# A transformer layer with FP4 weights: one of the five steps of a weight item's rounding moved from VectorE to GpSimd while the convolutions run

**Profiler page.** One profiled execution on the slowest core, in us unless ns is written; L12 is line 12 of the kernel. 1 busy time (PEld: TensorE's weight loads), 2 busy tenths in 40 slices (PEclk: granted clock), 3 DMA queues, 4 the chain that ended last, 5 costly groups with the idle time before them and its releaser, 6 DMA issues.

```text
span 1447.8 us, 20056 instructions; the slowest of 8 cores (1433.7 to 1447.8 us)
## 1 busy us (share of the span) xinstructions
PE 1314.3 (91%) x6152; PEld 593.7 (41%) x6152; DVE 1050.3 (73%) x1289; ACT 727.0 (50%) x1087; POOL 535.8 (37%) x488
## 2 busy tenths in 40 slices
PE   4899999998988979987988999889888899999996
PEld 2344444443433443322433444334333345554443
DVE  4599989999889946984888858998989637633211
ACT  3767667666666567874446754353543522222100
POOL 2123433423224323676233234554555412333300
PEclk9999999999999999999999999999999999999999
DMA  7969998867375786889985756479575499766643
GB/s 249 266 164 206 239 234 231 223 189 203 116 186 168 233 167 166 233 248 237 241 187 153 162 128 131 109 159 189 134 149 148 95 164 187 139 108 103 114 62 56
DMA packets 277800, 248.88 MB, mean 172 GB/s; under 512 B 229536, under 2 KB 229568, under 8 KB 277696
## 3 DMA queue, kind: packets, MB, share of 16 engines
q1 hardware_dynamic: 240672, 122.75, 42.1%
q0 software_dynamic: 33568, 116.47, 31.0%
q10 hardware_dynamic: 3456, 8.39, 1.9%
HBM read 128.01 MB, written 72.88 MB: 139 GB/s over the span
## 4 chain that ended last, share of the span: by engine, by line
PE 44%; DVE 24%; issue 14%; ACT 7%; DMA 7%; POOL 2%; DVEq 1%; ACTq 0%; SPq 0%; POOLq 0%
PE ps L1911 10%; PE ps L1861 9%; PE ps L1641 7%; PE ps L1676 6%; DVE scl L1298 5%; DVE val L1313 5%; PE ps L1880 3%; PE ps L1890 3%; DVE inv L1304 2%; DMA val<-w_gate 2%; POOL out L1494 2%; DVE val L1316 2%; DVE bnb L1229 2%; PE ps L1766 2%; DMA xb<-x_all 2%
## 5 line engine op out<-in xcount | busy, mean ns | idle before, releaser
L1494 POOL TENSOR_TENSOR out<-val,scl 128x1024 bf16<-128x1024 f32 x126 | 262.2, 2081 | 619.4 <-DVE val L1316 619.1
L1861 PE MATMUL ps<-rg,xqT 128*128 128x512 bf16 (+1 forms) x1536 | 320.1, 366 | 15.2 <-DVE val L1330 15.2
L1641 PE MATMUL ps<-wk,xT 128*128 128x512 bf16 x992 | 233.1, 381 | 9.8 <-ACT ksq L987 7.9
L1861 PEld LDWEIGHTS ps<-rg,xqT 128*128 128x128 bf16 x1536 | 150.5, 99 | 172.7 <-issue 25.7
L1017 ACT ACTIVATE mag<-val 128x1024 f32<-128x1024 f32 x126 | 132.5, 1052 | 160.7 <-DVE val L1306 160.5
L1676 PE MATMUL ps<-kphi,xn 128*128 128x512 bf16 x832 | 196.5, 384 | 8.2 <-DVE gsum L1267 8.2
L1313 DVE SCALAR_TENSOR_TENSOR val<-mag,val 128x1024 f32<-128x1024 f32 x126 | 170.1, 1350 | 40.7 <-ACT mag L1017 40.4
L1316 DVE SCALAR_TENSOR_TENSOR val<-mag,val 128x1024 f32<-128x1024 f32 x126 | 187.7, 1490 | 13.1
L1306 DVE TENSOR_TENSOR val<-val,inv 128x1024 f32<-128x1024 f32 x126 | 154.4, 1226 | 13.5 <-DVE inv L1304 0.5
L1298 DVE TENSOR_REDUCE scl<-val 128x64 f32<-128x1024 f32 x126 | 153.1, 1215 | 7.7 <-DMA val<-w_up 2.4
L1880 PE MATMUL ps<-x2T,c 128*128 128x512 bf16 x512 | 125.7, 403 | 34.5 <-ACT hdT L1197 34.5
(11 more groups left out here) (114 smaller groups left out, 1376.8 us busy)
## 6 DMA issues: line engine op xcount, KB each, us to landing
xb<-x_all SPq DMA_DIRECT2D x64, 512.0 KB, 6.0
val<-w_gate POOLq DMA_DIRECT2D x22, 512.0 KB, 6.6
val<-w_up POOLq DMA_DIRECT2D x22, 512.0 KB, 6.0
hqd<-out POOLq DMA_DIRECT2D x44, 256.0 KB, 3.2
val<-w_down POOLq DMA_DIRECT2D x22, 512.0 KB, 5.6
val<-x_all POOLq DMA_DIRECT2D x16, 512.0 KB, 5.8
x<-x_all SPq DMA_DIRECT2D x16, 512.0 KB, 5.0
y<-x POOLq DMA_DIRECT2D x16, 512.0 KB, 4.8
```

The source lines that it names most:

```text
L1494: engine.tensor_tensor(blk(out[sl][:]), blk(val[sl][:]), scl[sl][:].unsqueeze(2).broadcast_to([128, 64, QB]), ALU.mult).then_inc(G_out, 1)
L1641: mm = engine.matmul(B[k_bank(t, h)][:], xt[:, kc, i * 128:(i + 1) * 128], wk[kc][:, h * 512:(h + 1) * 512], start=kc == 0, stop=kc == 7)
L1861: mm = engine.matmul(bank[:, 0:w], xqT[t // 4][:, kc, (t % 4) * 128:(t % 4 + 1) * 128], ring[occ % 2][m][:, kc, 0:w], start=kc == 0, stop= ...
```

**Old kernel.**

| | us |
|---|---|
| median of 3 runs (1450.32 to 1454.76) | 1452.25 |
| profiled execution, its own time | 1449.44 |
| its span on the slowest core (cores: 1433.7 to 1447.8) | 1447.8 |
| TensorE busy | 1314.3 (91%) |
| VectorE busy | 1050.3 (73%) |
| ScalarE busy | 727.0 (50%) |
| GpSimd busy | 535.8 (37%) |
| product with the inverse scale, VectorE, L1306 x126 | 154.4, mean 1.226 |
| product with the scale, GpSimd, L1494 x126 | 262.2, mean 2.081 |

**Task.**

```python
def fp4_quant_dequant(x):               # blocks of 16 along the last dim
    scale = max(|xb|) / 6.0             # one per block
    scale = maximum(scale, 1e-12)
    xn = xb / scale
    idx = searchsorted(_MID, |xn|)
    return _GRID[idx] * sign(xn) * scale

def ffn(x, w_gate, w_up, w_down):       # 1024 -> 2816 -> 1024
    gate = q4(x) @ q4(w_gate).T
    y = q4(x) @ q4(w_up).T
    h = silu(gate) * y
    return q4(h) @ q4(w_down).T

xn = layernorm(x)
x = x + attn(xn, ...) + ffn(xn, w_gate, w_up, w_down)
# attn: linear attention (q, k through exp(-t*t/2)), projection, then
# conv1 (1024 -> 2048), gelu, conv2 (2048 -> 1024)
```

**Modification.** The product with the inverse scale (L1306) of the 27 weight items (2 g, 3 u, 22 d) whose beat comes after the first conv1 beat is made by GpSimd, at the end of the item's beat, behind what GpSimd finishes in that beat. All other items keep it on VectorE. ScalarE's magnitude waits for the engine that made the product. To have a semaphore for this, the three small loads that had `L_row` count on `L_cb`, and the thresholds on `L_cb` go up by 48; they stand for the same events.

```diff
 (plan)
+            it.on_pool = it.kind in 'gud' and (it.beat > last_front)
+            n_vu += not it.on_pool
+            n_gu += it.on_pool
+            it.scaled = n_gu if it.on_pool else n_vu
...
 (ScalarE, item_g)
-                ac.wait_ge(V_u, it.q)
+                if it.on_pool:
+                    ac.wait_ge(G_u, it.scaled)
+                else:
+                    ac.wait_ge(V_u, it.scaled)
...
 (VectorE, scale_blocks)
             engine.reciprocal(inv[sl][:], scl[sl][:]).then_inc(V_inv, 1)
+            if it.on_pool:
+                return
             ve.wait_ge(V_inv, it.q)
             engine.tensor_tensor(blk(val[sl][:]), blk(val[sl][:]),
                                  inv[sl][:].unsqueeze(2).broadcast_to([128, 64, QB]),
                                  ALU.mult).then_inc(V_u, 1)
...
 (GpSimd)
+        def scale_item(it):
+            sl = it.slot
+            gp.wait_ge(V_inv, it.q)
+            engine.tensor_tensor(blk(val[sl][:]), blk(val[sl][:]),
+                                 inv[sl][:].unsqueeze(2).broadcast_to([128, 64, QB]),
+                                 ALU.mult).then_inc(G_u, 1)
...
 (GpSimd, beat loop)
             for it in by_round[b]:
                 finish_item(it)
+            for it in by_beat[b]:
+                if it.quant and it.on_pool:
+                    scale_item(it)
```

More of the change, by code:

```diff
@@ L268, in build_nc @@
     by_mag = [[] for _ in range(NB + 2)]
-    n_quant = n_pool = n_gam = 0
+    n_quant = n_pool = n_gam = n_vu = n_gu = 0
     uses = [0] * NSLOT
@@ L357, in build_nc @@
     L_id = sem('l_ident')
-    L_row = sem('l_row')
     L_job = sems('l_job', NSLOT)
@@ L434, in build_nc @@
     G_yb = sem('g_yb')
+    G_u = sem('g_u')
     P_tr = sem('p_tr')
@@ L1015, in item_g @@
                 else:
-                    ac.wait_ge(L_cb, 16)
+                    ac.wait_ge(L_cb, 64)
                 engine.activation(mag[sl][:], val[sl][:], AF.Abs, scale=P22
@@ L1366, in down_sum @@
             ve.wait_ge(L_y[t % 4], 16 * (t // 4))
-            ve.wait_ge(L_cb, 32)
+            ve.wait_ge(L_cb, 80)
             engine.tensor_tensor(yo[t % 4][:, cs], B[dn_bank(t, hh)][:], gcb[:, cs], ALU.add
@@ L1542, in down_row @@
             gp.wait_ge(A_dn, 2 * t + 2)
-            gp.wait_ge(L_cb, 32)
+            gp.wait_ge(L_cb, 80)
             engine.tensor_tensor(yo[t % 4][:], yo[t % 4][:], gcb[:], ALU.add
@@ L1575, in gpsimd_program @@
                 engine.dma_start(e127[:], d_e127[:]).then_inc(L_const[4], 16)
[L1576 to L1579, removed]
+                engine.dma_start(gamrow[:], d_gamma[:]).then_inc(L_cb, 16)
+                engine.dma_start(pbrow[:], d_pb[:]).then_inc(L_cb, 16)
+                engine.dma_start(c2row[:], d_c2b[:]).then_inc(L_cb, 16)
+        gp.wait_ge(L_cb, 48)
         engine.tensor_tensor(gpb[:], pbrow[:], gamrow[:], ALU.mult).then_inc(G_row, 1)
```

**Effect.** The kernel needs nearly the same time, 0.49% more.

In 21 executions of each, the median of the changed kernel is 1458.55 us and that of the kernel before 1448.87 us. The ratio is 1.0049, with a 95% interval of 1.0033 to 1.0065: about 7 us slower.

What follows compares the result with a forecast made beforehand. The prediction took ScalarE's queue, waiting for the product, to tie the convolutions. 18 us of later gelu plus contention, less perhaps a third for VectorE's earlier scale, left 11 us more: 1463 us, between 1446 and 1482 us.

Steps and rivals of the forecast that it cites:

- What counts is when the product is ready, more than VectorE's busy time: Among the convolutions, ScalarE's queue ties the engines, none full; the product's readiness matters more than VectorE's 139.1 of 160 us.
- ScalarE's 95 us of waiting for VectorE's product: Among the convolutions, 41 waits of 2.3 us, with the gelu behind them, for which conv1's matmuls wait 34.5 us.
- The later product and the gelu behind it: In GpSimd's and ScalarE's queues: about 13 pairs, each with the gelu 1.4 us later, 18 us.
- Contention "up to 1.5 us for some of the 27": VectorE's rounding or scale steps meeting GpSimd's moved product lengthen, adding up to 1.5 us for some of the 27.
- The relief, "perhaps a third of it all": VectorE, spared the product, reaches its next scale up to 1.2 us earlier, taking back perhaps a third of the cost.
- The way to the other side that was named: VectorE's queue paces the pairs, GpSimd's product hides in ScalarE's wait: about 1438 us; chance of over 0.3% faster 0.17.

Runs made afterwards that it cites:

- both products: Kernel before, VectorE keeping all its products, plus 27 more of the same shape by GpSimd on a spare tile, nothing waiting for them: 1481.72 us, ratio 1.0197.
- all seven kernels: Kernel before, changed kernel, product left out, memsets waited for, spare product not waited for, the same half as long, before with spare product: ratios 0.9813 to 1.0197.

**Why the direction was right and the sum was right by luck.**

The main cause: GpSimd's product stops VectorE for about as long as the product had kept VectorE busy. The change moved the product with the inverse scale of 27 weight items, 33.1 us in all, from VectorE to GpSimd. It lengthened VectorE's rounding and scale steps by 39.1 us (mean of the 8 cores), so that VectorE was no less busy than before. With the product left out on both engines the kernel took 1421.7 us. With a product of the same shape put back on GpSimd, on a tile that nobody reads or waits for, it took 1454.9 us, 33 us more. With two memsets of about the same length in its place, which ScalarE did wait for, it took 1433.6 us, 12 us more. The changed kernel has both costs, and lies 34 us above the one with no product by its ratio ((1.0049 - 0.9813) x 1450 us); 12 and 33 are more than 34, so the two overlap, by some 10 us (15 us by the stage of the convolutions). Leaving the product out had gained 28 us. 28 us gained against 34 us paid is, within the intervals, the 7 us by which it is slower.

Point by point:

- "What counts is when the product is ready, more than VectorE's busy time": this step failed. Leaving 33.1 us of products out shortened the convolution stage by 28.6 us. With the spare product on GpSimd, ScalarE waited for none of the 27 products, VectorE's rounding and scale steps took 39.3 us more than with none, and the stage was 32.2 us longer; the kernel was no faster than before (1.0042), though their readiness held nobody up. So the stage goes by how long the engines are held up, VectorE above all, and not by when the product is ready. VectorE was busy 139 of 160 us there and looked as if it had slack, but what remained was mostly time in which it waited for ScalarE, which had itself waited for VectorE. I had read ScalarE's 95 us of waiting for VectorE's product as lateness of one operation; it looks now like a sign that VectorE's whole queue was late.
- The later product and the gelu behind it, put at 18 us: with memsets in the product's place 12 us of whole time (16.6 us of stage), of which about 5 us can be a stretched scale step. Right in kind, somewhat too large; and on top of the contention the wait for GpSimd's product adds only 2.0 us of stage, by the changed kernel against the one with the spare product.
- Contention "up to 1.5 us for some of the 27": the mechanism was read rightly from one pair of rows, a rounding step of 1.23 us alone and 2.77 us beside GpSimd. Its size was missed, and in the sum it got no number: 18 us less a third is 12 us, so it had in effect been left at nothing. The spare product that nobody waits for costs 33 us, 1.2 us for each of the 27; a part of it that is not known, at most about the 12 us of the memsets, can be GpSimd's fuller queue, and the rest is the two engines holding each other up. It is not some of the 27 but nearly all: 209 of 216 moved products on the 8 cores overlap a lengthened step of VectorE.
- The relief, "perhaps a third of it all", some 6 us: leaving the product out gained 28 us. Two errors of 20 to 35 us, in opposite directions, left a sum of +11 us where +7 us was measured. The direction, too, came out as forecast for another reason than the one that carried the sum: contention and not the later product.
- The way to the other side that was named, VectorE's queue as the pace and GpSimd's product hidden, 1438 us: its first half was right. Its second would have needed a product without contention; the memsets, which are nearly that, took 1433.6 us.

The clock carries part of these prices. After many of the longer waits conv1's matmuls run at the lower of TensorE's two levels (1.2 and 2.4 GHz). In the kernel before, core 1 (start, duration of 16 matmuls, idle before them; then a window, with the granted clock as its third number from the end):

```profile
926.65 3.62 PE L1880 MATMUL ps<-x2T,c 128*128 128x512 bf16 x16
...
935.02 5.74 PE L1880 MATMUL ps<-x2T,c 128*128 128x512 bf16 x16 [4.75 <-ACT hdT L1197]
...
936.00:938.00 2.00, 2.00 (x7) 0.65 (x5) 2.00 (x1) 0.87 (x1) 1.43 (x2) 0.50 0.00 0
```

At the lower level they start 0.43 us apart, at the higher 0.22 us. Of such slow matmuls (over 500 ns each) a core had in the stage 4 with the product left out, 30 with the memsets, 42 before, 32 after, 54 with the spare product and 77 with both products. At 0.21 us each (an estimate, and a bound, as it takes each for lost time) that is 8 of the 28.6 us that leaving the product out gained, and 10 of the 32.2 us that the spare product cost: a quarter to a third, and a consequence of the waits. It does not explain the 7 us, for the changed kernel has 10 slow matmuls fewer than the one before, about 2 us the other way. TensorE's mean granted clock agrees: 0.982 on nearly all cores with the product left out, 0.972 to 0.978 before, 0.972 to 0.976 after and 0.963 to 0.968 with both products.

What stays open: how the 10 to 15 us that the two costs share are divided, how much of the 33 us is GpSimd's fuller queue, and whether another place for the product in GpSimd's queue would have met VectorE less. None of these was tried.

**What to carry to other kernels.**

Before work goes from VectorE to GpSimd, look at what VectorE runs at the same moment: if it is operations with two SBUF inputs, or tensor_scalar, count most of GpSimd's duration as VectorE's and expect little relief: here each product of 1.94 us on GpSimd lengthened VectorE's steps by 1.4 us (39.1 us for 27), more than the 1.23 us that it had cost there. Look for one meeting of the two engines in the trace and price it for all the moved operations. And an engine that is 87% busy, and whose waits are on a partner that waits for it in turn, can be what paces the stage, as VectorE very likely was here. Leaving the disputed operation out once gives the floor; it takes out the operation's time and its wait together, so a second run, with an operation that nobody waits for, is needed to part them.

**What the runs showed of the hardware.**

- VectorE's scale step, 64 elements a partition and 0.20 us alone, took 2.42 us beside GpSimd's product: in this case a short operation stood still as long as a long one. It stretches beside GpSimd's memset too (mean 0.48 us against 0.35 us in the stage), while the rounding steps with two inputs do not (120.8 against 121.5 us). For the rounding steps that agrees with the Trainium skill, "SBUF — State Buffer", section "Who interferes with whom", by which an operation with two inputs contends with a GpSimd operation that reads SBUF and not with one that only writes.
- GpSimd's product is longer in turn: 1.94 us undisturbed, 2.19 us on average in the changed kernel, 2.43 us as a spare product and 2.78 us when VectorE keeps its own product as well.
- VectorE's block maximum (L1298, a tensor_reduce) did not stretch: a mean of 1.20 to 1.21 us in all seven kernels (core 1).
- The product with the scale, which GpSimd makes in both kernels (L1494), held VectorE up already before the change: 144 rounding steps on the 8 cores overlap it and are over 1.3 us long, and what they and the scale steps lose by it comes to about 33 us for each core in the stage.
